# Attention with four PSUM banks in one set, and products run between the groups of turned probabilities

### Which function is being tuned?

```python
x = x * s1[:, None, :]
x = (x - mu) * jax.lax.rsqrt(var + EPS_IN)
q = heads(jnp.einsum('bsh,oh->bso', x, q_weight) * q_dc[:, None, :])
k = heads(jnp.einsum('bsh,oh->bso', x, k_weight) * k_dc[:, None, :])
v_flat = jnp.einsum('bsh,oh->bso', x, v_weight) * v_dc[:, None, :] * s2[:, None, :]
attn = softmax(jnp.einsum('bhqd,bhkd->bhqk', q, k) * scale, axis=-1)
out = jnp.einsum('bhqk,bhkd->bhqd', attn, v).transpose(0, 2, 1, 3).reshape(B, S, H)
out = jnp.einsum('bsh,oh->bso', out, w_weight) * w_dc[:, None, :]
skip = jnp.einsum('bsh,oh->bso', v_flat, u_weight) * u_dc[:, None, :]
return out + skip
```

### What does the change do?

The banks `main` and `side` become one set of four, `bank_a` to `bank_d`, and each product and each turned tile has its bank from a table by batch or chunk. The 12 matmuls of a product can be issued in pieces. `turns_and` issues the turned probabilities of a batch with 5, 3 and 4 matmuls of a product between and behind its groups: the product of u of batches 0, 1 and 3 beside the turns of batches 0, 1 and 2, and the next quad's first product of k beside the turns of batch 3. The waits follow the banks. Scores of batch 0 wait for each chunk of q and k by itself. ScalarE's, VectorE's and GpSimd's orders are changed as shown.

```diff
-        main = [m.ps(f"main{i}", [P, 512]) for i in range(2)]
-        side = [m.ps(f"side{i}", [P, 4, S]) for i in range(2)]
+        bank_a, bank_b, bank_c, bank_d = (m.ps(n, [P, 4, S]) for n in ("bank_a", "bank_b", "bank_c", "bank_d"))
+        of_q, of_k, of_v = (bank_a, bank_b, bank_a, bank_b), (bank_c, bank_a, bank_c, bank_a), (bank_b, bank_c, bank_a, bank_c)
+        of_vT, of_nT = (bank_d, bank_b, bank_d, bank_b), (bank_b, bank_b, bank_a, bank_b)
+        of_u, of_w = (bank_c, bank_c, bank_d, bank_c), (bank_c, bank_c, bank_c, bank_b)
...
@@ gpsimd, step
                     add_x(q, 0)
+                    finish(q, 0)
                     add_x(q, 1)
-                    finish(q, 0)
+                    finish(q, 1)
                     add_x(q, 2)
-                    finish(q, 1)
                     add_x(q, 3)
...
@@ tensor
+            def turn_probs(q, b, i, last=False):
+                bank = (bank_a, bank_b)[i % 2]
+                pe.wait_ge(s["p_done"], 8 * q + 2 * b + i // 2 + 1)
+                if i >= 2:
+                    pe.wait_ge(s["pT_copied"], 16 * q + 4 * b + i - 1)
+                elif b == 0 and i == 0:
                     pe.wait_ge(s["v_done"], 4 * q + 3)
+                elif b == 0:
+                    pe.wait_ge(s["vT_low"], 4 * q + 4)
                 elif b == 3 and not last:
+                    pe.wait_ge(s["q_done"], 4 * q + 7 + i)
+                elif b < 3 and not last and (b, i) != (1, 0):
+                    pe.wait_ge(s["n_low"], 4 * q + 4 + {(1, 1): 1, (2, 0): 3, (2, 1): 4}[b, i])
+                for j in range(4):
+                    mm = pe.transpose(bank[:, j], probs[:, b % 2, j, i * S:(i + 1) * S], k["ident"][:])
+                mm.then_inc(s["pT_ready"], 1)
...
+            def turns_and(q, b, product, last=False):
+                turn_probs(q, b, 0, last)
+                product(0, 5)
+                turn_probs(q, b, 1, last)
+                turn_probs(q, b, 2, last)
+                product(5, 8)
+                turn_probs(q, b, 3, last)
+                product(8, 3 * KC)
...
@@ tensor, step
                 if before:
-                    turn_probs(q - 1, 3)
+                    turns_and(q - 1, 3, lambda first, last: k_chunk(q, 0, first, last))
                     mix(q - 1, 3)
-                k_chunk(q, 0)
+                else:
+                    k_chunk(q, 0)
...
-                u_product(q, 0)
-                turn_probs(q, 0)
+                turns_and(q, 0, lambda first, last: u_product(q, 0, first, last))
                 mix(q, 0)
-                u_product(q, 1)
-                score(q, 2)
                 if after:
                     turn_norm(q + 1, 0)
                 w_product(q, 0)
-                turn_probs(q, 1)
+                score(q, 2)
+                turns_and(q, 1, lambda first, last: u_product(q, 1, first, last), not after)
                 mix(q, 1)
-                u_product(q, 2)
                 if after:
                     turn_norm(q + 1, 1)
                 w_product(q, 1)
-                score(q, 3)
                 if after:
                     turn_norm(q + 1, 2)
-                turn_probs(q, 2)
-                mix(q, 2)
+                u_product(q, 2)
                 if after:
                     turn_norm(q + 1, 3)
-                u_product(q, 3)
+                score(q, 3)
+                turns_and(q, 2, lambda first, last: u_product(q, 3, first, last), not after)
+                mix(q, 2)
...
@@ scalar, step
                 if before:
-                    exponents(q - 1, 3, (1, 2, 3))
+                    exponents(q - 1, 3, range(4))
                     copy_probs(q - 1, 3)
+                if now:
+                    copy_k(q, 0)
+                if before:
                     out_high(q - 1, 3)
...
-                exponents(q, 1, (0, 1))
+                exponents(q, 1, (0,))
                 v_high(q, 2)
                 v_high(q, 3)
-                copy_probs(q, 0)
+                copy_probs(q, 0, (0,))
+                exponents(q, 1, (1,))
+                copy_probs(q, 0, (1, 2, 3))
+                out_high(q, 0)
                 exponents(q, 1, (2,))
-                out_high(q, 0)
-                exponents(q, 1, (3,))
                 if after:
                     norm_high(q + 1, 0)
+                exponents(q, 1, (3,))
+                copy_probs(q, 1)
                 exponents(q, 2, (0,))
-                copy_probs(q, 1)
+                out_high(q, 1)
                 exponents(q, 2, (1,))
-                out_high(q, 1)
                 if after:
                     norm_high(q + 1, 1)
                 exponents(q, 2, (2, 3))
                 if after:
                     norm_high(q + 1, 2)
-                exponents(q, 3, (0,))
+                    norm_high(q + 1, 3)
                 copy_probs(q, 2)
                 out_high(q, 2)
-                if after:
-                    norm_high(q + 1, 3)
...
@@ vector, step
                 scale_u(q, 0)
+                out_rest(q, 0)
                 shares(q, 1, 0)
-                out_rest(q, 0)
-                scale_u(q, 1)
-                most(q, 2)
-                shares(q, 1, 1)
                 if after:
                     norm_low(q + 1, 0)
                 scale_w(q, 0)
+                shares(q, 1, 1)
+                most(q, 2)
+                scale_u(q, 1)
                 out_rest(q, 1)
+                if after:
+                    norm_low(q + 1, 1)
                 shares(q, 2, 0)
+                scale_w(q, 1)
+                if after:
+                    norm_low(q + 1, 2)
+                shares(q, 2, 1)
                 scale_u(q, 2)
                 if after:
-                    norm_low(q + 1, 1)
-                scale_w(q, 1)
-                shares(q, 2, 1)
+                    norm_low(q + 1, 3)
                 most(q, 3)
-                if after:
-                    norm_low(q + 1, 2)
+                scale_u(q, 3)
                 out_rest(q, 2)
-                if after:
-                    norm_low(q + 1, 3)
-                scale_u(q, 3)
```

More of the change, by code:

```diff
@@ L1269, in _, with split_products @@
         def _(pe):
-            def split_products(out, lhs, rhs, sem):
+            def split_products(bank, lhs, rhs, sem, first=0, last=3 * KC):
+                out = bank[:].rearrange("p a t -> p (a t)")
                 terms = [(lp, rp, i) for lp, rp in ((0, 0), (1, 0), (0, 1)) for i in range(KC)]
-                for at, (lp, rp, i) in enumerate(terms):
+                for at in range(first, last):
+                    lp, rp, i = terms[at]
                     mm = pe.matmul(out, lhs(lp, i), rhs(rp, i), start=at == 0, stop=at == len(terms) - 1)
-                mm.then_inc(s[sem], 1)
+                if last == len(terms):
+                    mm.then_inc(s[sem], 1)
             norm_part = (n_high, n_low)
@@ L1281, in turn_norm @@
                 pe.wait_ge(s["n_ready"], 4 * nq + b + 1)
[L1282 to L1285, removed]
+                if b == 3:
+                    pe.wait_ge(s["n_low"], 4 * nq + 2)
+                elif b == 1 and isinstance(nq, int) and nq == 0:
+                    pe.wait_ge(s["n_low"], 1)
                 for c in range(KC):
-                    mm = pe.transpose(side[1][:, c], xs[:, b, c * P:(c + 1) * P], k["ident"][:])
+                    mm = pe.transpose(of_nT[b][:, c], xs[:, b, c * P:(c + 1) * P], k["ident"][:])
                 mm.then_inc(s["nT_ready"], 1)
@@ L1292, in q_chunk @@
                     pe.wait_ge(s["n_low"], 4 * q + 4)
[L1293 to L1296, removed]
-                else:
-                    pe.wait_ge(s["q_done"], 4 * q + 1)
-                    reached(pe, s["w_done"], 4 * q - 1)
-                split_products(main[(0, 1, 1, 0)[c]][:], lambda part, i: wq[part][:, i, c * P:(c + 1) * P], lambda part, i: norm_part[part][:, i], "q_ready")
@@ L1302, in k_chunk @@
[L1302 to L1310, removed]
@@ L1312, in v_rows @@
-            def v_rows(q, b):
-                pe.wait_ge(s["k_copied" if b < 2 else "v_done"], 4 * q + (b + 3 if b < 2 else b - 1))
-                split_products(main[b % 2][:], lambda part, i: norm_part[part][:, i, b * S:(b + 1) * S], lambda part, i: wv[part][:, i], "v_ready")
+                elif c >= 2:
+                    pe.wait_ge(s["q_done"], 4 * q + c - 1)
+                split_products(of_q[c], lambda part, i: wq[part][:, i, c * P:(c + 1) * P], lambda part, i: norm_part[part][:, i], "q_ready")
@@ new lines, in k_chunk @@
+            def k_chunk(q, c, first=0, last=3 * KC):
+                if first == 0:
+                    if c == 0:
+                        reached(pe, s["w_done"], 4 * q - 1)
+                    elif c == 1:
+                        pe.wait_ge(s["q_done"], 4 * q + 3)
+                    else:
+                        pe.wait_ge(s["k_copied"], 4 * q + c - 1)
```

(91 more changed lines are left out.)

### Where does the old version spend its time?

The page is one execution under the profiler, slowest core; times in us unless marked ns, Lnnn a source line. Parts: engine busy times, 40 slices in busy tenths (PEclk is TensorE's granted clock), DMA queues, the critical chain, the costliest instruction groups (busy, mean ns, idle before and its releaser), DMA issues. The chain is left out here.

```text
span 4145.4 us, 67773 instructions
## 1 busy us (share of the span) xinstructions
PE 3722.0 (90%) x22120; PEld 2239.3 (54%) x22120; DVE 2976.1 (72%) x3486; ACT 1395.2 (34%) x3618; POOL 1556.8 (38%) x1324
## 2 busy tenths in 40 slices
PE   8999996499999999999997999788888888888887
PEld 4555554333323323333335888666677777666775
DVE  5999999599989989989995555455545455555453
ACT  3666665111111111111112111244444444444443
POOL 2888888255445544445444000012211121122111
PEclk9999997599999999999998999899999999999998
DMA  3444443689988889888876666423222222222221
GB/s 129 148 158 149 159 150 138 146 181 189 186 174 184 181 166 185 187 172 182 172 171 258 253 248 245 123 77 85 84 73 78 76 89 78 76 83 83 73 64 44
DMA packets 296096, 590.64 MB, mean 142 GB/s; under 512 B 62048, under 2 KB 111824, under 8 KB 277968
## 3 DMA queue, kind: packets, MB, share of 16 engines
q1 hardware_dynamic: 243152, 487.29, 45.0%
q10 hardware_dynamic: 47616, 83.91, 7.3%
q0 software_dynamic: 5120, 16.78, 1.0%
HBM read 400.12 MB, written 187.70 MB: 142 GB/s over the span
## 5 line engine op out<-in xcount | busy, mean ns | idle before, releaser
L860 DVE CUSTOM_DVE_ANT_0 sc_state<-sc_state,sc_bx_ps,sc_kc 128x1024 f32<-128x1024 f32 x1024 | 1297.7, 1337 | 50.7 <-PE sc_bx_ps L786 49.2
L812 PE MATMUL sc_y_ps<-sc_state,sc_c_cols 128*32 128x512 f32 x4088 | 552.6, 613 | 0.0
L786 PEld LDWEIGHTS sc_bx_ps<-sc_x_rows,sc_b_rows 48*128 48x128 bf16 x2048 | 98.5, 93 | 699.9 <-DVE sc_state L860 440.3
L786 PE MATMUL sc_bx_ps<-sc_x_rows,sc_b_rows 48*128 48x512 bf16 x2048 | 405.3, 393 | 75.6 <-DMA sc_x_rows<-xparts 35.8
L258 PE MATMUL fr_xr_ps<-fr_xT,win 128*128 128x512 f32 x1024 | 461.6, 594 | 0.0
L1473 ACT ACTIVATE at_probs<-at_scores,at_less 128x128 f32<-128x128 f32 x1024 | 360.1, 389 | 165.4 <-DVE at_less L1581 165.4
L892 ACT ACTIVATE sc_gate<-sc_gate_ps 128x512 f32<-128x512 f32 x128 | 76.5, 597 | 868.6 <-issue 627.3
L1231 POOL TENSOR_TENSOR scales<-scales,at_x 128x512 f32<-128x512 f32 x64 | 94.6, 1478 | 728.3 <-DVE scales L1601 728.3
L297 DVE SCALAR_TENSOR_TENSOR fr_conv<-fr_xr_ps,conv_w,fr_conv 128x508 f32<-128x508 f32 (+2 forms) x384 | 284.4, 741 | 74.6 <-ACT fr_conv L354 65.6
L258 PEld LDWEIGHTS fr_xr_ps<-fr_xT,win 128*128 128x128 f32 x1024 | 195.3, 191 | 210.2 <-issue 206.8
L749 POOL TENSOR_TENSOR sc_b_rows<-sc_b_rows,sc_mask 112x1024 bf16<-112x1024 bf16 x128 | 270.8, 2138 | 14.6 <-DMA sc_b_rows<-bparts 14.4
(11 more groups left out here) (204 smaller groups left out, 7269.8 us busy)
## 6 DMA issues: line engine op xcount, KB each, us to landing
sc_x_rows<-xparts SPq DMA_DIRECT2D x384, 256.0 KB, 8.9
xparts<-fr_parts SPq DMA_DIRECT2D x384, 128.0 KB, 1.7
dx<-fr_dx SPq DMA_DIRECT2D x64, 512.0 KB, 2.6
sc_dx<-dx SPq DMA_DIRECT2D x256, 128.0 KB, 11.3
gate<-sc_gate ACTq DMA_DIRECT2D x128, 256.0 KB, 9.5
y<-sc_y ACTq DMA_DIRECT2D x256, 128.0 KB, 6.2
me_y<-y SPq DMA_DIRECT2D x32, 1024.0 KB, 9.1
me_gate<-gate SPq DMA_DIRECT2D x64, 512.0 KB, 6.9
```

Source lines behind the costliest of these rows:

```text
L786: mm = pe.matmul(bx_ps[g][:, dh * 512:(dh + 1) * 512], b_rows[rows, par, g, t], x_rows[rows, par, g, t * 512:(t + 1) * 512], start=True, s ...
L812: mm = pe.matmul(y_ps[t // 4][rows, :], c_cols[:, at_par, g, t], state[:, t % 2, g, dh * 512:(dh + 1) * 512], start=t % 4 == 0, stop=t % 4 ...
L860: op = nc.vector._custom_dve(bass.dve_ops.TENSOR_ADD_SAT, out=state[:, t % 2, g], in0=state[:, 1 - t % 2, g], in1=bx_ps[g][:], s0=kc[:, pa ...
```

### How fast was the old version?

| | |
|---|---|
| time, median of 3 runs | 4150.32 us (4145.65 to 4153.95) |
| time of the profiled execution | 4147.09 us |
| its span | 4145.4 us |
| TensorE matmul busy, whole span | 3722.0 us, 90% |
| VectorE, ScalarE, GpSimd busy, whole span | 72%, 34%, 38% |
| 3300 to 3400 us, in attention: matmul, VectorE, ScalarE, GpSimd busy | 86.34, 48.08, 45.77, 19.29 us |
| subtraction of VectorE behind the copy of the mix (at_o_low), mean of one | 692 ns |

### What happened to the run time?

Change in run time: -5.1%.

| | before | after |
|---|---|---|
| time, median of 4 runs | 4148.66 us (4145.65 to 4153.95) | 3939.78 us (3935.64 to 3941.66) |
| span of the profiled execution | 4145.4 us | 3940.0 us |
| from the first scores of one quad to those of the next (timeline) | 92.16 us | 79.09 us |
| TensorE's idle time in one quad, summed from the timeline | 12.40 us | 2.47 us |

The ratio is 0.9494, with a 95% interval of 0.9477 to 0.9510: 209 us less, 5.1%. One quad is 13.07 us shorter, and the spans differ by 205.4 us, 15.7 times that. Everything ahead of attention takes as long as it did: the first scores start at 2678.2 us before and 2678.1 us after.

What follows compares the result with a forecast made beforehand. TensorE was taken to set the end. Savings of 11 to 12 us per group of four, cut to 8.5 us for missed waits, times 15.5 groups gave about 130 us: 4020 us, between 3960 and 4105 us.

Steps and rivals of the forecast that it cites:

- the copy waits: TensorE's 0.25 and 0.69 us waits at each batch's turns and mix, covered by product pieces: some 3.8 us per group of four.
- the bank waits: TensorE's waits of 0.77 and 1.53 us for a bank, said to shrink with four banks.
- the 4.30 us: TensorE's longest wait, for a ScalarE copy queued behind exponents that await the next maximum; said to go.
- the 1.1 us twice: Added cost: products of w for the first two batches wait for copy (0.61 us) and subtraction (0.69 us) behind their mix.
- the slow stretch: Eight turns behind the longest pause take 1.97 instead of 1.07 us; should go with it, about 2.5 us in all.
- the walk through the new orders: Hand count from first product of u to next q: 32 to 33 us for the 43.4 us stretch.
- 1.5 us at the third and fourth turns: Added cost: these turns may still wait for shares and for copies queued behind exponents, about 1.5 us.
- the changes between turns and products: Added cost on TensorE of switching between turns and products, about 1.2 us.
- the discount on it: For waits the hand count misses, 8.5 us per group of four was taken instead of 11 to 12 us.
- the fourth turns and the scores, 1 us: Outside the 43.4 us stretch, 1 us saved per group of four at the fourth turns and scores.
- The way to the other side: Shared banks tie ScalarE and VectorE to TensorE; three 3 us pauses and 2.5 us slow stretches: near 4190 us; slower, chance 0.07.

### Why the prediction named the mechanism and missed the time

**What made the kernel faster.** Two things of almost equal size, both on TensorE, the engine that sets the end. With neither of them (products whole, ScalarE's exponents ahead of its copies, and one product of u back behind the mix, but with the four banks, the finer waits of the first scores and the lesser orders) the kernel took 4132.68 us, 14 us under the kernel before. The bank waits of 0.77 and 1.53 us were gone in it, but waits of 0.85, 0.94 and 1.23 us at other places had come.

- One pause per quad (a group of four batches), about 100 us in all. ScalarE, which works in order, had a group of exponents ahead of the copies of turned probabilities, and the exponents waited for the maximum of scores made just before. TensorE stood for 4.30 us per quad and then ran a stretch at 0.50 of its clock, which is 1.2 GHz of 2.4. Putting the copies first took the kernel from 4132.68 to 4032.74 us; moving one product of u between those scores and the turns, with the copies still late, from 4132.68 to 4049.56 us. In the kernel before, the copies first, alone, gave 4069.59 us, 79 us less.
- The pieces of products between the turned groups, 96 us. With them issued whole ahead of the turns, all else as in the change, the kernel took 4035.84 instead of 3939.78 us. The pieces cover the 0.25 and 0.69 us of copies at each batch, 1.23 us of exponents between copies of batch 0, and part of what late copies are left: with the pieces kept and the exponents back ahead of the copies the pause was 2.55 us, and 43.7 us were lost.

**Right: where the time lies.** The prediction said that TensorE sets the end, that the copy waits, the bank waits and the 4.30 us would go, and that products of w would wait for their subtraction instead. Idle time before the turned probabilities fell from 118.0 to 6.1 us and before the mix from 42.6 to nothing. The wait at the products of w measured 0.86 us twice per quad, for the 1.1 us twice foreseen. It put the 4.30 us and the slow stretch behind it at 6.8 us per quad, 105 us in 15.5 quads; 100 us were measured with the products whole. One reading was off: every other engine was said to be busy for about half of the time, which holds for VectorE and ScalarE (48.08 and 45.77 us in 100), while GpSimd was busy for 19.29 us.

**Right in its sum, partly by luck: the walk through the new orders.** The prediction followed TensorE through the new program order, adding durations and waits. It gave 32 to 33 us for the stretch from the first product of u to the next q, which took 43.4 us before. The trace shows 32.64 us. Two errors cancel in it. It counted 3.7 us of waits (1.1 us twice, and 1.5 us at the third and fourth turns); the trace has 2.12 us (0.86 us twice, 0.40 us once). The work itself and the changes between turns and products were put at 29.2 us (28 and 1.2 us) and took 30.5 us.

**Wrong: the discount on it.** The step that failed reads "I expect waits that this walk misses, and take 8.5 us" per group of four, where the walk had 11 to 12 us. The trace shows 13.07 us, 92.16 to 79.09. No missed wait of that size came: what was left of idle time in a quad is 0.86 us twice, 0.40 us at the second turns of batch 0, and 0.35 us that was there before, 2.47 us in all. That step alone moves the forecast from about 3970 (11.5 us times 15.5 groups) to 4020 us. It is 3 of the 4.57 us by which a quad was missed; without it the forecast would still have been 30 us above the measured 3939.78 us.

**Wrong: the fourth turns and the scores, 1 us.** The rest of the quad became 2.3 us shorter (48.75 to 46.45 us). The turns of batch 3 with their mix took 4.65 us from the first turn to the next product; with the product of k taken out (2.72 us) they take 2.90 us, 1.75 us less. The profile of the kernel before prints 1.29 us of idle time at that place (0.35, 0.25 and 0.69 us) and 0.88 us before the first scores, so the 1 us was too low by the printed waits alone. And a wait also exposes the tail of the work ahead of it: four turns take 0.36 us where the next instruction follows at once (3326.77 to 3327.13) and 0.60 us until they end. The finer waits of the first scores gave another 0.8 us: from the last third of the last product of k to the first product of v it is 2.28 instead of 3.05 us. Small delays elsewhere took 0.2 us back. The pieces were undersized too: the prediction put the copy waits that they cover at 3.8 us per quad, 59 us in all. Without the pieces 96 us were lost, with 1.23 us per quad of exponents and the tails among them.

**Half right: the slow stretch.** The prediction put 2.5 us per quad on it and tied it to the 4.30 us. In the change it is gone: granted clock 1.00 over the stage, for 0.96. But it does not hang on that pause alone. In the kernel before with only the copies put first, the pause shrank to 0.30 us, and yet in 7 of 14 quads the mix of batch 1 took 1.93 instead of 1.08 us, behind pauses of 1.53, 0.25 and 0.69 us; in one of them the clock was 0.63 and then 0.52. Over 2700 to 3900 us it was 0.98, half of the way to 1.00. So that kernel saved 79 us, less than the 95 us or so that the pause and the whole slow stretch came to. In its other 7 quads, and in all 15 quads of the kernel before between 2700 and 4100 us, the same three pauses left the mix at 1.08 us, so these pauses do not decide it by themselves, and what else does stays open. The section "A second HAM failure mode: psum-queue depth-cycling" of the Trainium skill's page "TensorE: Matmul & The Clock Gate" says that frequent small idle times between groups of matmuls can make the clock alternate between its two levels; the 1.93 us behind three short pauses agree with it. Of the 96 us of the pieces at most about 12 are clock, an estimate: without them it was 0.99 over 1200 us of the stage, with them 1.00.

**The way to the other side** did not come. The prediction feared that the shared banks would tie ScalarE and VectorE more closely to TensorE, with pauses of 3 us; no new pause was longer than 0.86 us.

### What carries over to other kernels?

Look for an engine that works in order and sits idle in front of an instruction while a ready one that others need stands behind it; here one such place cost 100 us of 4150. Before adding up the worth of two cures, ask whether they cure the same wait: the new order and the moved product were worth 100 and 83 us alone, and 97 us together (4132.68 to 4035.84 us). And when a walk through the new program order, with durations and waits written down, gives a time for a stretch, forecast that time: a general discount for the unknown, with no wait named for it, was about two thirds of the error here (3 of 4.57 us per quad). Most of the rest was a wait counted too low, in part for want of the tail that a wait exposes.

### What did the runs show of the hardware?

A single pause did not decide TensorE's clock. With the exponents back ahead of the copies and the pieces kept, a pause of 2.55 us stood in every quad, and in 14 of 16 quads the matmuls behind it kept their pace (in the quad looked at, the mix took 1.08 us); the clock over 2700 to 3900 us was 1.00. In the kernel before with only the copies put first, three pauses of 1.53, 0.25 and 0.69 us within 5 us were followed by matmuls at half pace in 7 of 14 quads and by full pace in the other 7; in the kernel before itself, pauses like them were followed by full pace in all 15 quads between 2700 and 4100 us, and one of 4.30 to 4.39 us by half pace in all 15 (eight turns took 1.94 to 1.97 instead of 1.07 us). The Trainium skill's page "TensorE: Matmul & The Clock Gate", in "Part 1: The HAM clock gate", describes the throttled level as the default, from which activity releases the array. The cases do not contradict that picture, but no run here tested it by itself, and none shows why the same pauses cost the clock in one quad and not in the next.
